# Wide attention in phases of half the queries, maxima in two-bank products, one turning product, values of four heads at a time

## Time and profile before

| What | Before |
|---|---|
| Median of three runs | 3778.53 us (3777.54 to 3788.09) |
| Profiled execution: its own time, its span | 3784.01 us, 3782.3 us |
| TensorE busy, whole span | 3203.7 us (85%) |
| VectorE, ScalarE, GpSimd busy, whole span | 2715.9, 2129.9, 1554.3 us |
| 3000 to 3100 us (inside the wide attention): TensorE, VectorE, ScalarE, GpSimd busy; granted clock | 93.84, 69.69, 45.83, 74.58 us; 0.97 |
| 2050 to 2100 us (its opening): TensorE, VectorE busy; granted clock | 37.41, 40.14 us; 0.56 |
| TensorE busy: L1590 queries and keys, L1598 values, L1623 sums, L1633 output | 74.4, 66.0, 32.1, 40.8 us |
| L1614 turning products: count, busy, idle time just before | 272, 32.8 us, 55.0 us |

### The profile page before, as it was taken

One profiled execution on the slowest core, in us unless ns is written; L12 is line 12 of the kernel. 1 busy time (PEld: TensorE's weight loads), 2 busy tenths in 40 slices (PEclk: granted clock), 3 DMA queues, 4 the chain that ended last, 5 costly groups with the idle time before them and its releaser, 6 DMA issues. The chain is left out here.

```text
span 3782.3 us, 49438 instructions
## 1 busy us (share of the span) xinstructions
PE 3203.7 (85%) x15231; PEld 1014.0 (27%) x15263; DVE 2715.9 (72%) x3691; ACT 2129.9 (56%) x3405; POOL 1554.3 (41%) x1381
## 2 busy tenths in 40 slices
PE   2899966399996688888866999999999999999996
PEld 1233323033332311111133233333333322333333
DVE  3888844577783399999974766776677666677775
ACT  1577754177674399999953344444444444444443
POOL 1356112011111000000012577777777777777772
PEclk7899987599997755555566899999999999999997
DMA  3122110211110211121100000000000000000000
GB/s 119 64 90 84 51 31 23 86 48 55 55 48 26 46 13 19 13 18 14 12 0 1 1 1 1 1 1 1 1 1 1 1 1 1 1 1 1 1 1 12
DMA packets 74652, 89.21 MB, mean 24 GB/s; under 512 B 47732, under 2 KB 57975, under 8 KB 73400
## 3 DMA queue, kind: packets, MB, share of 16 engines
q1 hardware_dynamic: 74392, 86.23, 9.1%
q0 software_dynamic: 32, 0.00, 0.0%
HBM read 67.97 MB, written 17.83 MB: 23 GB/s over the span
## 5 line engine op out<-in xcount | busy, mean ns | idle before, releaser
L1546 POOL TENSOR_TENSOR wi_acc<-wi_acc,wi_pr 128x1024 f32<-128x1024 f32 x448 | 1098.4, 2470 | 196.0 <-ACT wi_pr L1747 194.7
L1747 ACT ACTIVATE wi_pr<-ps,wi_undo 128x1024 f32<-128x1024 f32 x512 | 568.0, 1113 | 754.6 <-PE ps L1572 727.4
L1805 DVE TENSOR_REDUCE wi_pmax<-ps 128x1 f32<-128x512 f32 x1088 | 717.8, 688 | 250.7 <-PE ps L1606 244.3
L691 ACT ACTIVATE na_pr<-ps 128x512 f32<-128x512 f32 (+3 forms) x1280 | 602.7, 538 | 231.7 <-PE ps L575 184.9
L730 DVE TENSOR_REDUCE na_pmax<-ps 128x8 f32<-128x1024 f32 x480 | 568.2, 1219 | 136.2 <-PE ps L624 130.3
L1043 PE MATMUL ps<-di_qs,di_ks 72*128 72x512 bf16 x1024 | 529.0, 621 | 90.0 <-ACT ps L1071 27.8
L1054 DVE TENSOR_REDUCE di_m_head<-ps 128x1 f32<-128x1024 f32 x512 | 580.6, 1212 | 17.7 <-PE ps L1043 15.2
L1581 PE MATMUL ps<-wi_pr,wi_v 128*64 128x512 f32 x2048 | 566.6, 632 | 12.8 <-DVE wi_ou L1842 12.8
L1071 ACT ACTIVATE ps<-ps,di_m_head 128x1024 f32<-128x1024 f32 x512 | 557.1, 1088 | 28.2 <-DVE di_m_head L1054 28.2
L558 POOL TENSOR_SCALAR_AFFINE_SELECT na_pr<-na_pr 128x128 f32<-128x128 f32 x512 | 149.5, 292 | 701.3 <-ACT na_pr L691 701.2
L1606 PE MATMUL ps<-wi_kk,wi_qq 128*128 128x512 f16 x1088 | 375.5, 396 | 21.9 <-DVE wi_kk L1797 15.4
(11 more groups left out here) (271 smaller groups left out, 3009.8 us busy)
## 6 DMA issues: line engine op xcount, KB each, us to landing
q_parts<-na_qp SPq DMA_DIRECT2D x9, 512.0 KB, 3.8
k_parts<-na_kp SPq DMA_DIRECT2D x9, 512.0 KB, 4.1
na_qs<-q_parts SPq DMA_DIRECT2D x48, 96.0 KB
na_ks<-k_parts SPq DMA_DIRECT2D x48, 96.0 KB
bf_table<-f_up SPq DMA_DIRECT2D x9, 512.0 KB, 3.9
bf_table<-f_down SPq DMA_DIRECT2D x9, 512.0 KB, 4.9
di_qs<-dq_parts SPq DMA_DIRECT2D x144, 32.0 KB
di_ks<-dk_parts SPq DMA_DIRECT2D x144, 32.0 KB
```

The lines of the kernel that those rows point to most:

```text
L691: nc.scalar.activation(pr[:, (h * TT + t) % PRING, q:q + m], ps[:, (h * NP + n) % SRING, 0:m], ACT.Exp).then_inc(exped.sem, 1)
L1546: nc.gpsimd.tensor_tensor(part, so_far, pr[:, n % RING, :], ALU.add).then_inc(summed.sem, 1 + (n == 3) * NH)
L1747: nc.scalar.activation(pr[:, n % RING, :], ps[:, slot(n):slot(n) + 2, :].rearrange("p a b -> p (a b)"), ACT.Exp, scale=undo[:, b:b + 1]).t ...
L1805: nc.vector.tensor_reduce(pmax[:, j:j + 1], take(e0 + j, first), AX.X, ALU.max).then_inc(took_v.sem, 1)
```

```diff
+    NPH, STEPS = 2 * H, TT // 2
     KR = HD + MAX_PARTS
-    n_sum, n_qk, n_v, n_out, n_max, n_turn = NH, CH, 2, NH * GROUPS, TT * CH, CH
-    AT_QK = n_sum
-    AT_V = AT_QK + n_qk
-    AT_MAX = AT_V + n_v
-    AT_TURN = AT_MAX + n_max
-    AT_OUT = AT_TURN + n_turn
-    START_ORDER = "a" * (n_qk + n_v) + "v" * (n_max + n_turn)
-    BODY_ORDER = "v" * n_sum + "a" * (n_qk + n_v) + "v" * (n_max + n_turn + n_out)
-    END_ORDER = "v" * (n_sum + n_out)
-    START, BODY = len(START_ORDER), len(BODY_ORDER)
-    BODY_A, BODY_V, START_V = BODY_ORDER.count("a"), BODY_ORDER.count("v"), START_ORDER.count("v")
-    RINGB, OUTB = 4, 6
-    assert BODY % 2 == 0 and START % 2 == 0 and START_ORDER.count("a") == BODY_A and NP % RING == 0
-    VB = TT // n_v
+    GROUPS, GH = P // HD, 4
+    SRING, PRING, CTXB, SLOTB = 3, 6, 3, 4
+    TH = HALF // P
+    NM, EARLY = 2 * TH, 4
+    NPIECE = 2 * TT
     bv0 = COLS.index("d_bv0")
+    def entries_of(p):
+        h, b = divmod(p, 2)
+        for i in range(STEPS):
+            for j in (2 * i, 2 * i + 1):
+                q, m = (p + 1, EARLY + j) if EARLY + j < NM else (p + 2, EARLY + j - NM)
+                if q < NPH:
+                    yield i, ("v", "max", q, m)
+            if b == 0 and h + 1 < H and i < 2:
+                yield i, ("a", "qk", h + 1, i)
+            if b == 1 and i == 3 and h // GH + 1 < H // GH:
+                yield i, ("a", "value", h // GH + 1, h % GH)
+            if p and i == 2:
+                yield i, ("v", "sum", p - 1, 0)
+            if p and i == 5:
+                yield i, ("v", "out", p - 1, 0)
+            if p + 1 < NPH and i == 6:
+                yield i, ("a", "turn", p + 1, 0)
+    opening = [("a", "qk", 0, i) for i in range(2)] + [("a", "value", 0, i) for i in range(GH)]
+    opening += [("v", "max", 0, m) for m in range(NM)] + [("v", "max", 1, m) for m in range(2)]
+    opening += [("a", "turn", 0, 0)] + [("v", "max", 1, m) for m in range(2, EARLY)]
+    order = opening + [key for p in range(NPH) for _, key in entries_of(p)] + [("v", "sum", NPH - 1, 0), ("v", "out", NPH - 1, 0)]
+    number = {key: n for n, key in enumerate(order)}
+    taken = {"a": [0], "v": [0]}
+    for key in order:
+        for taker in "av":
+            taken[taker].append(taken[taker][-1] + (key[0] == taker))
...
+            @block.sync
+            def _(sp):
+                for p in range(NPH):
+                    sp.wait_ge(took_a.sem, took_a.base + taken["a"][number["a", "turn", p, 0] + 1])
+                    h, b = divmod(p, 2)
+                    for i in range(MAX_PARTS):
+                        sp.dma_start(ql[HD + i:HD + i + 1, h % 2, b * HALF:(b + 1) * HALF], mt[i * TH:(i + 1) * TH, :]
+                                     ).then_inc(shifted.sem, 16)
+                sp.wait_ge(shifted.sem, shifted.base + 16 * MAX_PARTS * NPH)
...
+                for p in range(NPH):
+                    for t in range(1, TT):
+                        n = TT * p + t
+                        pool.wait_ge(exped.sem, exped.base + 2 * (n + 1))
+                        if t == 1 and p >= 2:
+                            pool.wait_ge(given.sem, given.base + number["v", "sum", p - 2, 0] + 1)
+                        if t > 1:
+                            pool.wait_ge(summed.sem, summed.base + adds(p, t - 1))
+                        so_far = acc[:, p % 2, :] if t > 1 else pr[:, (n - 1) % PRING, :]
+                        nc.gpsimd.tensor_tensor(acc[:, p % 2, :], so_far, pr[:, n % PRING, :], ALU.add).then_inc(summed.sem, 1)
...
+                def slot(key):
+                    e = number[key]
+                    if e >= 2:
+                        pe.wait_ge(took[order[e - 2][0]].sem, took[order[e - 2][0]].base + taken[order[e - 2][0]][e - 1])
+                    return ps[:, bank(key):bank(key) + 2, :]
+                def score(p, n):
+                    (h, b), (t, c) = divmod(p, 2), divmod(n, 2)
+                    index = p * NPIECE + n
+                    if index >= SRING:
+                        pe.wait_ge(exped.sem, exped.base + index - SRING + 1)
+                    if n == 0:
+                        pe.wait_ge(shifted.sem, shifted.base + 16 * MAX_PARTS * (p + 1))
+                        pe.wait_ge(cut.sem, cut.base + 2 * (h + 1))
+                        pe.wait_ge(cast.sem, cast.base + 4 * (h + 1))
+                    q = slice(b * HALF + c * BANK, b * HALF + (c + 1) * BANK)
+                    out = ps[:, index % SRING, :]
+                    nc.tensor.matmul(out, kk[:, h % 2, t * P:(t + 1) * P], qq[:, h % 2, q], start=True, stop=False)
+                    nc.tensor.matmul(out, kh[:, h % 2, t * P:(t + 1) * P], ql[:, h % 2, q], start=False,
+                                     stop=True).then_inc(scored.sem, 1)
+                def apply(p, t):
+                    h, n = p // 2, TT * p + t
+                    pe.wait_ge(exped.sem, exped.base + 2 * (n + 1))
+                    if t == 0 and p:
+                        pe.wait_ge(ctx_out.sem, ctx_out.base + p)
+                    v = vf[:, h // GH % 2, t, h % GH * HD:(h % GH + 1) * HD]
+                        mm = nc.tensor.matmul(ps[g * HD:(g + 1) * HD, CTXB, :], v, lanes(pr[:, n % PRING, :], g),
+                                              start=(t == 0), stop=(t == TT - 1), tile_position=(0, g * HD))
...
+                def project_v(g, i):
+                    out = slot(("a", "value", g, i))
+                    for n in range(4):
+                        t = 4 * i + n
+                        mm = nc.tensor.matmul(out[:, n // 2, (n % 2) * GH * HD:(n % 2 + 1) * GH * HD], XN[:, t * P:(t + 1) * P],
+                                              w["d_v"][:, g * GH * HD:(g + 1) * GH * HD], start=True, stop=True)
+                    mm.then_inc(given.sem, 1)
+                def maxima(p, j):
+                    (h, b), (i, m) = divmod(p, 2), divmod(j, 2)
+                    if j == 0 and b == 0:
+                        pe.wait_ge(cast.sem, cast.base + 4 * h + 3)
+                        pe.wait_ge(cut.sem, cut.base + 2 * h + 1)
+                    out = slot(("v", "max", p, j))
+                    q = slice(b * HALF + i * P, b * HALF + (i + 1) * P)
+                    for c in range(2):
+                        mm = nc.tensor.matmul(out[:, c, :], qq[:, h % 2, q], kk[:, h % 2, chunk(2 * m + c)], start=True, stop=True)
+                    mm.then_inc(given.sem, 1)
+                def turn(p):
+                    out = slot(("a", "turn", p, 0))
+                    pe.wait_ge(maxed.sem, maxed.base + 4 * (p + 1))
+                    nc.tensor.matmul(out[0:MAX_PARTS * TH, 0, 0:P], mparts[:, :, :].rearrange("p a t -> p (a t)"),
+                                     w["identh"][:, :], start=True, stop=True).then_inc(given.sem, 1)
+                def sums(p):
+                    out = slot(("v", "sum", p, 0))
+                    pe.wait_ge(summed.sem, summed.base + adds(p, TT - 1))
+                    for g in range(GROUPS):
+                        mm = nc.tensor.matmul(out[g * HD:(g + 1) * HD, 0, :], w["ones"][:, 0:HD], lanes(acc[:, p % 2, :], g),
+                                              start=True, stop=True, tile_position=(0, g * HD))
+                    mm.then_inc(given.sem, 1)
+                def project_out(p):
+                    out = slot(("v", "out", p, 0))
+                    pe.wait_ge(normed.sem, normed.base + p + 1)
+                    for g in range(GROUPS):
+                        mm = nc.tensor.matmul(out[:, g, :], w["d_o"][g * HD:(g + 1) * HD, p // 2 * E:(p // 2 + 1) * E],
+                                              cn[g * HD:(g + 1) * HD, :], start=True, stop=True, tile_position=(g * HD, 0))
+                    mm.then_inc(given.sem, 1)
...
+                for p in range(NPH):
+                    mine = list(entries_of(p))
+                    for i in range(STEPS):
+                        for n in range(4 * i, 4 * i + 4):
+                            score(p, n)
+                        for at, key in mine:
+                            if at == i and key[1] == "max":
+                                maxima(key[2], key[3])
+                        apply(p, 2 * i)
+                        for at, key in mine:
+                            if at == i and key[1] != "max":
+                                extra(key)
+                        apply(p, 2 * i + 1)
+                sums(NPH - 1)
+                project_out(NPH - 1)
...
+                def take_turn(p):
+                    got = take(("a", "turn", p, 0))
+                    if p:
+                        act.wait_ge(shifted.sem, shifted.base + 16 * MAX_PARTS * p)
+                    nc.scalar.activation(mt[:, :], got[0:MAX_PARTS * TH, 0, 0:P], ACT.Copy).then_inc(took_a.sem, 1)
...
+                def take_context(p):
+                    act.wait_ge(applied.sem, applied.base + TT * (p + 1))
+                    if p:
+                        act.wait_ge(normed.sem, normed.base + p)
```

(143 more changed lines are left out.)

309 lines of the change are left out of this document (65 added, 244 removed).

## The result

| What | Before | After |
|---|---|---|
| Median of the runs | 3783.31 us (4 runs, 3777.54 to 3796.7) | 3594.97 us (4 runs, 3590.83 to 3597.86) |
| Ratio to before, 95% interval | | 0.9497 (0.9467 to 0.9526) |
| Profiled execution, span | 3784.01, 3782.3 us | 3590.83, 3588.8 us |
| Wide attention: end of the last scale copy to the first statistics behind it | 2034.56 to 3717.03: 1682.5 us | 2030.76 to 3523.41: 1492.7 us |
| of that: to the first score | 75.9 us | 50.3 us |

The stage lost 189.8 us: 25.6 in the opening, 151.8 in the heads, 12.3 at the end (before, the end also holds two scores of a seventeenth head that nobody reads, and the value products of the last two pieces).

What follows compares the result with a forecast made beforehand. TensorE was taken to set the pace of the wide attention. The stage was summed as 1237 + 160 + 64 + 40 + 12 = 1513 us, 169 less than before, giving 3610 us, range 3560 to 3690.

Steps and rivals of the forecast that it cites:

- TensorE sets the pace and 1237 us of its work do not change: Wide attention: VectorE and ScalarE wait for TensorE; its 512 pieces (1019 us) and 1024 maxima (218 us) stay.
- The opening takes 40 us: Start of the wide attention, with 16 wider reductions, projections, cuts and the row transfer: 40 us where about 75 stand.
- 160 us of extra products and 64 us of stalls: Wide attention: all remaining extra products 160 us; remaining stalls 2 us a phase, 64 us.
- The end: Close of the wide attention stage, put at 12 us.
- the two-slot ring: Phase starts: with the transfer chain, exposed 6 us or more beyond counted stalls in each of 32 phases, about 3800 us.
- The turning products shrink from 272 to 32: TensorE in the wide attention: 272 turning products, 33 us busy with 55 us idle before them, become 32.
- Values of four heads, projected together, halve their 66 us: TensorE's value projection in the wide attention: four heads per product should halve its 66 us.
- VectorE has about 31 us of work in a phase: Phases of about 45 us: VectorE about 31 us, GpSimd 37, ScalarE under 30, so the other engines still fit.
- The other side, an exposed transfer chain: Each phase's first score waits for a turned row through ScalarE and a transfer; about 3800 us if exposed; slower 0.05.

## Why the prediction was right, and which of its terms were off

The forecast was 3610 us, in a range of 3560 to 3690, faster with a chance of 0.92; measured were 3594.97 us, 0.9497 of the time before (0.9467 to 0.9526). The main cause of the gain is that TensorE, which sets the pace of the wide attention, no longer stands still at the boundary between two heads. Before, two pieces around that boundary took 11.36 us on average where their products need 5.04 us: TensorE waited about 3.3 us for the turned maxima and then ran for some microseconds at half its clock (granted 0.55). That is 6.3 us a head and 101 us, set against the 190 us that the stage lost. About 2 of the 3.3 us were a small VectorE operation that lasted as long as the GpSimd addition beside it; no run took this away alone. The maxima now run 1.25 phases ahead, the turning product stands 5.8 us before the first score, and scores follow on without a gap. How this is known:

- With the turning product moved one step later and nothing added, the new kernel lost 96 to 101 us of its gain (3690.97 us).
- With the maxima and turns moved forward in the old kernel, the boundary's 6.2 us a head vanished from the trace; the time was nevertheless 93 us longer, because four maxima to a piece ran into the ring of two slots (192 us by the lengths of its pieces). With the second pair of turns one piece later, and a copy of the keys moved ahead of the maxima, the old kernel was 39 us faster.
- The old kernel's loop written out was worth nothing (ratio 1.0003), and the new kernel with eight two-column turning products in place of the single one took the same time (3593.46 us).

The 101 us are not the whole account. Also gone are a stop at each head's start, for VectorE's copy of the context or at the loop's jump (1.9 us on average, 31 us in all), and one ahead of each head's first maxima (1.4 us, 22 us in all). The opening gave 26 us, the end 12, values of four heads at a time about 30 (26 to 34 by the run that projects one head at a time), and the steps of scores, maxima and values about 44 (below). Together that is some 265 us; the new phases pay about 70 us for waits of their own, which leaves the 190 us to within 10 us or so. Net of these, less waiting is about 80 us of the gain. The two smaller stops and the steps were read from the traces and not tried one by one. A small part of the whole is work for nobody: the old kernel prepared a seventeenth head that no one reads (1088 maxima products where the new one has 1024), 13 us at 0.21 us a product.

Step by step:

- *TensorE sets the pace and 1237 us of its work do not change.* The first half held: it is busy 96.21 of 100 us in the stage after. The size was too high. A step of four scores, four maxima products and two value products took 4.66 us, 256 of them 1193 us; the forecast's 1237 us are 4.83 us a step. In the kernel before a piece's scores took 0.97 us and its values 1.01 us from start to start (first lines below); in the new step, side by side with their like, four scores of half the width took 1.84 us and two value products 1.87 us, so "does not change" was wrong by 44 us. Why products side by side take less time was not tried.
- *The opening takes 40 us.* It took 50.3. The 16 maxima were about as forecast (18.35 us for 20), but the value bias as 16 one-column products took 6.9 us ahead of the first projection, and the value products of four heads 10 us, with the granted clock at 0.74 from 2044.0 to 2057.1 us, before the first maximum.
- *160 us of extra products and 64 us of stalls.* Together 231 us remain beside the steps, the opening and the end (1492.7 - 1193 - 50.3 - 17.9), against 224: right, and in its parts too, as the extra products are busy 161 us in the phases and some 70 us are left. The end took 17.9 us for 12, as the last sums waited 6.7 us for GpSimd. The waits are partly where the two-slot ring was feared, 23.4 us before maxima and 23.7 us before output products in the phases, all for VectorE (33.0 and 28.1 us in the rows below, which hold the opening and the end too).
- *The turning products shrink from 272 to 32.* They did, but their number was not what cost. In the old place one or the other group of eight waited; in the new place eight of them instead of one make a phase 0.2 us longer on average, and the kernel's time is the same. The forecast counted 33 us busy and 55 us idle as one thing; only the idle part, and the half clock behind it, which the forecast did not name, was to be had.
- *Values of four heads, projected together, halve their 66 us.* 34.3 us busy after: right.
- *VectorE has about 31 us of work in a phase.* 993 us in 32 phases, 31.0: right (and GpSimd 36.7 us for 37, ScalarE 25.2 for under 30). But single operations lasted longer than they need: the normalisation took 2.47 us on average, the 8-column scaling 2.06 us, where 0.69 and 0.17 us were seen with GpSimd idle.
- *The other side, an exposed transfer chain.* A score waiting on the turned row through ScalarE and a transfer was the way in which the change could have lost. At its place the chain fits, by 2.8 us or so: 3.0 us from turning product to score are needed, and 5.8 us are there. One step later it does not, which was the run of 3691 us.

So the total is right in part by luck: the steps came out 44 us under the forecast, and the opening, the end and the rest together some 24 us over it.

A piece of the kernel before at the loop's jump: scores, values, next scores (the first line also shows the stop of 1.91 us).

```profile
2907.17 0.60 PE L1569 MATMUL ps<-wi_qq,wi_kk 128*128 128x512 f16 x2 [1.91 <-issue]
...
2908.14 1.08 PE L1581 MATMUL ps<-wi_pr,wi_v 128*64 128x512 f32 x4
2909.15 0.60 PE L1569 MATMUL ps<-wi_qq,wi_kk 128*128 128x512 f16 x2
```

The groups of the stage after on which these points rest (line, engine, operation, operands, count | busy us, mean ns | idle before, releasers):

```profile
L1604 PE MATMUL ps<-wi_kk,wi_qq 128*128 128x512 f16 x1024 | 274.6, 380 | 33.0 <-DVE XT L1819 16.1 <-DVE wi_pmax L1769 9.0 <-DVE wi_rc L1804 7.2
...
L1812 DVE TENSOR_TENSOR wi_cn<-wi_ou,wi_rc 128x512 f32<-128x512 f32 x32 | 79.0, 2468 | 0.2
...
L1777 DVE TENSOR_SCALAR wi_nmax<-wi_rmax 128x8 f32<-128x8 f32 x32 | 65.9, 2060 | 1.1
...
L1628 PE MATMUL ps<-wi_cn,d_o 64*128 64x512 f32 x128 | 39.3, 692 | 28.1 <-DVE wi_pmax L1769 23.7 <-DVE wi_cn L1812 4.3
...
L1590 PE MATMUL ps<-d_v,XN 128*128 128x256 f32 x128 | 34.3, 418 | 2.8 <-ACT wi_v L1697 2.8
```

## What to carry to other kernels

When one engine sets the pace in program order, look at the two or three microseconds around each change of head or tile before counting its products: here a wait of 3.3 us cost another 3.0 us at half clock, and one of 1.8 us another 1.3 us. Move the preparation a whole phase ahead rather than a piece ahead, so that a small operation that happens to run long beside another engine isn't waited for, and keep its rate even: more products to a piece through the same two slots cost 192 us where the wait that they avoided was 100 us. Merging small products is worth the time that they take between others, not the time that the engine waits around them.

## What the runs showed of the hardware that was not expected

A short VectorE operation can last as long as GpSimd's addition beside it. The 8-column scaling took 0.17 us in the opening, where GpSimd is idle, and 2.06 us on average in the stage; in the old kernel with its turns spread, the 16-column subtraction, begun at 2986.01 us beside an addition that ran from 2986.00 to 2988.34 us, ended at 2988.38 us. The normalisation of 128 x 512 took 0.69 us once GpSimd was done, at the end of the stage, and 2.47 us on average:

```profile
3517.72 0.69 DVE L1812 TENSOR_TENSOR wi_cn<-wi_ou,wi_rc 128x512 f32<-128x512 f32 x1
```

The maxima, which read PSUM, took 1.21 us in either place. The Trainium skill, "SBUF — State Buffer", section "Who interferes with whom", says that VectorE and GpSimd share a pair of ports as an exclusive lock, that the one which issues first keeps it for its whole instruction, and that VectorE operations with two inputs in SBUF or in a two-port mode are the ones concerned; the times above agree for the subtraction and the normalisation, which have two inputs, and in which mode the scaling runs no trace shows.

The granted clock of TensorE fell to half behind an idle time of 1.79 us (the new kernel with the turning product one step later): it was 0.50 from 2762 to 2764 us and 1.00 again from 2765 us. This made each such wait cost about 3 us instead of 1.8: 96 us measured for 55.0 us of idle time.
